# Attention rebuilt on three engines, the conv's patch normed by ScalarE, y normed by ScalarE

### Which function is being tuned?

```python
# layer 0, on x normed over all its positions
scores = einsum("bnqhd,bnkhd->bnqkh", q, k) * scale + bias[:, None]
weights = softmax(scores, axis=-2)
out = einsum("bnqkh,bnkhd->bnqhd", weights, v).reshape(b, n, n, d)
x = x + out @ Wo * sigmoid(xn @ Wg)
# layer 1
xz = xn @ W_in.T
xc, z = split(xz, 2, axis=-1)
xc = silu(depthwise_conv3x3(xc) + conv_b)
y = four_scans(xc)
y = (y - mu) * rsqrt(var + LN_EPS) * ln_w + ln_b
x = x + (y * silu(z)) @ W_out.T
```

### What was edited?

Attention: q is kept as two versions, even and odd heads, with the other head's rows of each pair scaled by zero, and a score multiplies 64 rows at one of two row positions of TensorE, not 128. Bias and maximum are one VectorE operation for each head instead of an add and a reduction for all four. The sigmoid is exp, ln(1 + .) and exp on ScalarE, one step in each of three blocks, in place of exp on ScalarE and an add and a reciprocal in four parts on VectorE; VectorE copies g out of PSUM with a floor of -80. VectorE inverts the sums of a block ahead of the next maximum, not after it. Conv: ScalarE norms the patch, VectorE keeps the four edges; four chunks, not five, are projected ahead of the second pair of taps. Output: ScalarE norms y with a shift that VectorE makes; the order of steps changes on PE and on ScalarE.

```diff
-    q = sb("q", [P, J, HEADS, T])
+    q, scale_of = sb("q", [P, J, 2, T]), sb("scale_of", [P, 2])
...
+        nc.gpsimd.memset(scale_of[:, :], 0.0).then_inc(scale_built, 1)
+        for h in range(HEADS):
+            pool.wait_ge(scale_built, h + 1)
+            nc.gpsimd.memset(scale_of[h * HD:(h + 1) * HD, h % 2:h % 2 + 1], SCALE).then_inc(scale_built, 1)
...
-            wait(pe, biased, count(t, b - 1))
+            wait(pe, topped, count(t, b - 1))
             q0, k0 = row * N + qc * P, row * N
-            for h in range(HEADS):
-                ins = nc.tensor.matmul(S_ps[:, h, :], q[:, t.j, h, q0:q0 + P], k[:, t.j, k0:k0 + N],
-                                       start=True, stop=True)
+            for h in (0, 2, 1, 3):
+                pair = slice(h // 2 * 2 * HD, (h // 2 + 1) * 2 * HD)
+                ins = nc.tensor.matmul(S_ps[:, h, :], q[pair, t.j, h % 2, q0:q0 + P], k[pair, t.j, k0:k0 + N],
+                                       start=True, stop=True, tile_position=(h // 2 * 2 * HD, 0))
...
-            for h in range(HEADS):
-                rows = slice(h * HD, (h + 1) * HD)
-                ins = nc.scalar.activation(q[rows, t.j, h, :], pr_ps[rows, 0, :], ACT.Copy, scale=SCALE)
+            for odd in range(2):
+                ins = nc.scalar.activation(q[:, t.j, odd, :], pr_ps[:, 0, :], ACT.Copy, scale=scale_of[:, odd:odd + 1])
             ins.then_inc(q_copied, 1)
...
-        def exp_g(t):
-            wait(act, g_made, t.upto(1, 1))
-            wait(act, gated_made, t.upto(1, 1 - J))
-            nc.scalar.activation(gate[:, t.j, :], pr_ps[:, 0, :], ACT.Exp, scale=-1.0).then_inc(g_exp, 1)
+        def make_gate(t, stage):
+
+            here = gate[:, t.j, :]
+            if stage == 0:
+                wait(act, g_copied, t.upto(1, 1))
+                nc.scalar.activation(here, here, ACT.Exp, scale=-1.0).then_inc(gate_step, 1)
+            elif stage == 1:
+                wait(act, gate_step, t.upto(3, 1))
+                nc.scalar.activation(here, here, ACT.Ln, bias=1.0).then_inc(gate_step, 1)
+            else:
+                wait(act, gate_step, t.upto(3, 2))
+                nc.scalar.activation(here, here, ACT.Exp, scale=-1.0).then_inc(gate_step, 1)
...
-                if b == 0:
-                    exp_g(t)
+                if b >= 1:
+                    make_gate(t, b - 1)
...
-        def make_gate(t, stage):
-            if stage == 0:
-                wait(dve, g_exp, t.upto(1, 1))
-                nc.vector.tensor_scalar(gate[:, t.j, :], gate[:, t.j, :], 1.0, None, ALU.add).then_inc(gate_step, 1)
-            else:
-                part = slice((stage - 1) * P, stage * P)
-                wait(dve, gate_step, t.upto(1 + T // P, 1))
-                nc.vector.reciprocal(gate[:, t.j, part], gate[:, t.j, part]).then_inc(gate_step, 1)
-
-        def maximum(t, b):
-
+        def copy_g(t):
+            wait(dve, g_made, t.upto(1, 1))
+            wait(dve, gated_made, t.upto(1, 1 - J))
+            nc.vector.tensor_scalar(gate[:, t.j, :], pr_ps[:, 0, :], FLOOR, None, ALU.max).then_inc(g_copied, 1)
+
+        def may_maximum(t, b):
             wait(dve, scored, count(t, b))
             wait(dve, exped, count(t, b - 2))
             wait(dve, lowered, count(t, b - 4))
-            nc.vector.tensor_tensor(S[:, b % 2, :, :], S_ps[:, :, :], bias[:, b % KC, :, :], ALU.add)\
-              .then_inc(biased, 1)
-            wait(dve, biased, count(t, b))
-            nc.vector.tensor_reduce(top[:, b, :], S[:, b % 2, :, :], AX.X, ALU.max).then_inc(topped, 1)
+
+        def maximum(t, b):
+
+            for h in range(HEADS):
+                ins = nc.vector.tensor_tensor_reduce(out=S[:, b % 2, h, :], in0=S_ps[:, h, :], in1=bias[:, b % KC, h, :],
+                                                     scale=1.0, scalar=LOWEST, op0=ALU.add, op1=ALU.max,
+                                                     accum_out=top[:, b, h:h + 1])
+            ins.then_inc(topped, 1)
...
-                if b < BLOCKS - 1:
-                    maximum(t, b + 1)
-                    negate(t, b + 1)
-                elif after:
-                    maximum(after, 0)
-                    negate(after, 0)
+                ahead = (t, b + 1) if b < BLOCKS - 1 else (after, 0) if after else None
+                if ahead:
+                    may_maximum(*ahead)
                 if b >= 1:
                     invert(t, b - 1)
                 elif before:
                     invert(before, BLOCKS - 1)
+                if ahead:
+                    maximum(*ahead)
+                    negate(*ahead)
                 if b >= 2:
                     make_OT(t, b - 2)
                 elif before:
@@ -677,28 +689,24 @@
                     norm(after)
                 if after and b == 1:
                     copy_k(after)
-                if b < 3 and before:
-                    make_gate(before, b + 2)
-                if b == 2:
-                    make_gate(t, 0)
+                if b == 0:
+                    copy_g(t)
                 if b == 0 and before and t.number() != 1:
                     measure(t.moved(-2))
                 if b == 3:
                     if before:
                         make_gated(before)
-                    make_gate(t, 1)
...
+        nc.vector.scalar_tensor_tensor(out=shift[:, :], in0=mean[:, :], scalar=-1.0, in1=rstd[:, :],
+                                       op0=ALU.mult, op1=ALU.mult).then_inc(shift_made, 1)
...
-        def norm(t):
-            wait(dve, raw_loaded, t.upto(16, 16))
-            wait(dve, summed, t.upto(HALVES * SUMS, -HALVES * SUMS))
-            nc.vector.tensor_scalar(patch[:, t.j, :, :], raw[:, :, :], mean[:, :], rstd[:, :], ALU.subtract, ALU.mult)\
-              .then_inc(normed, 1)
+        def close_edges(t):
...
-                    norm(t.next())
+                    close_edges(t.next())
...
-                        project(*after, range(0, 5) if pair == 0 else range(5, XCHUNKS))
+                        project(*after, range(XBANKS) if pair == 0 else range(XBANKS, XCHUNKS))
...
+        def norm(t):
+            wait(act, raw_loaded, t.upto(16, 16))
+            wait(act, summed, t.upto(HALVES * SUMS, -HALVES * SUMS))
+            nc.scalar.activation(patch[:, t.j, :, :], raw[:, :, :], ACT.Identity, scale=rstd[:, :], bias=shift[:, :])\
+              .then_inc(normed, 1)
...
+                if half == 0 and t.next():
+                    norm(t.next())
...
-        def normalize(t):
+        def make_shift(t):
             wait(dve, r_made, t.upto(1, 1))
-            wait(dve, y_turned, t.upto(1, 1 - J))
-            for q in range(Q):
-                ins = nc.vector.tensor_scalar(yn[:, t.j, q, :], y[:, t.j, q, :], mv[:, t.j, q, 0:1], r[:, t.j, q:q + 1],
-                                              ALU.subtract, ALU.mult)
-            ins.then_inc(yn_made, 1)
+            wait(dve, yn_made, t.upto(1, 1 - J))
+            nc.vector.scalar_tensor_tensor(out=shift[:, t.j, :], in0=mv[:, t.j, :, 0], scalar=-1.0, in1=r[:, t.j, :],
+                                           op0=ALU.mult, op1=ALU.mult).then_inc(shift_made, 1)
...
             take_z(t)
+            if back(t, 2):
+                take_out(back(t, 2))
             if back(t, 1):
                 turn_y(back(t, 1))
-            if back(t, 2):
-                take_out(back(t, 2))
...
+        def normalize(t):
+            wait(act, shift_made, t.upto(1, 1))
+            wait(act, y_turned, t.upto(1, 1 - J))
+            for q in range(Q):
+                ins = nc.scalar.activation(yn[:, t.j, q, :], y[:, t.j, q, :], ACT.Identity, scale=r[:, t.j, q:q + 1],
+                                           bias=shift[:, t.j, q:q + 1])
+            ins.then_inc(yn_made, 1)
...
+            if back(t, 2):
+                affine(back(t, 2))
             silu(t)
+            if back(t, 1):
+                normalize(back(t, 1))
             if back(t, 3):
                 store(back(t, 3))
-            if back(t, 1):
-                affine(back(t, 1))
```

More of the change, by code:

```diff
@@ L304, in attention_phase @@
     SCALE = float(C) ** -0.5
+    LOWEST, FLOOR = -3.0e38, -80.0
     sb = lambda name, shape: es.enter_context(nc.sbuf_tensor(f"at_{name}", shape, F32))
@@ L336, in attention_phase @@
         sem, ("normed", "q_made", "k_made", "g_made", "v_made", "out_made"))
-    q_copied, k_copied, g_exp, v_copied = map(sem, ("q_copied", "k_copied", "g_exp", "v_copied"))
+    q_copied, k_copied, g_copied, v_copied = map(sem, ("q_copied", "k_copied", "g_copied", "v_copied"))
+    scale_built = sem("scale_built")
     gate_step, gated_made, x1_made, measured = map(sem, ("gate_step", "gated_made", "x1_made", "measured"))
-    scored, biased, topped, lowered, exped = map(sem, ("scored", "biased", "topped", "lowered", "exped"))
+    scored, topped, lowered, exped = map(sem, ("scored", "topped", "lowered", "exped"))
     inverse_spread = sem("inverse_spread")
@@ L357, in _ @@
```

(59 more changed lines are left out.)

### Where does the old version spend its time?

One profiled execution on the slowest core, in us unless ns is written; L12 is line 12 of the kernel. 1 busy time (PEld: TensorE's weight loads), 2 busy tenths in 40 slices (PEclk: granted clock), 3 DMA queues, 4 the chain that ended last, 5 costly groups with the idle time before them and its releaser, 6 DMA issues. The chain is left out here.

```text
span 27768.6 us, 566793 instructions
## 1 busy us (share of the span) xinstructions
PE 23654.1 (85%) x165188; PEld 18815.5 (68%) x165188; DVE 26333.7 (95%) x26859; ACT 25211.4 (91%) x50927; POOL 23223.6 (84%) x10973
## 2 busy tenths in 40 slices
PE   7999887888888888888888888888888888888877
PEld 4666436777777777777777766766666666666665
DVE  6999888999999999999999999999999999999998
ACT  6777448999999999999999999999999999999963
POOL 2111007999999999999999999999999999999974
PEclk8999999999999999999999999999999999999999
DMA  5111343333333333333333333334434333334356
GB/s 166 39 39 40 99 140 116 120 120 119 119 120 120 119 119 121 119 119 119 120 120 119 126 133 134 133 133 133 134 133 134 133 133 134 133 132 133 133 163 196
DMA packets 1633936, 3414.46 MB, mean 123 GB/s; under 512 B 262497, under 2 KB 854881, under 8 KB 1625577
## 3 DMA queue, kind: packets, MB, share of 16 engines
q1 hardware_dynamic: 1542632, 3210.00, 35.2%
q0 software_dynamic: 23552, 168.85, 1.5%
q10 hardware_dynamic: 67584, 33.56, 0.4%
HBM read 2890.26 MB, written 521.67 MB: 123 GB/s over the span
## 5 line engine op out<-in xcount | busy, mean ns | idle before, releaser
L1392 DVE TENSOR_TENSOR_SCAN sc_h<-sc_dA,sc_h,sc_b_ps 128x512 f32<-128x512 f32 x16256 | 19377.1, 1259 | 145.2 <-ACT sc_dA L1314 85.7
L1242 POOL TENSOR_TENSOR sc_hC<-sc_h,sc_Cb 128x1024 f32<-128x1024 f32 x8192 | 19174.5, 2382 | 255.0 <-DVE sc_h L1392 248.8
L1314 ACT ACTIVATE sc_dA<-sc_dt,sc_A 128x512 f32<-128x512 f32 x16384 | 10677.6, 715 | 0.0
L1325 ACT ACTIVATE sc_bT_s<-sc_duT,sc_BT 128x256 f32<-128x256 f32 x24576 | 10446.9, 502 | 225.1 <-PE sc_b_ps L1478 225.1
L1499 PE MATMUL sc_y_ps<-sc_ident,sc_hC 128*128 128x128 f32 x65536 | 8883.4, 282 | 1.5 <-POOL sc_hC L1242 1.2
L1478 PE MATMUL sc_b_ps<-sc_ident,sc_bT_s 128*128 128x128 f32 x49152 | 6766.0, 278 | 2353.3 <-ACT sc_bT_s L1325 1988.6
L1478 PEld LDWEIGHTS sc_b_ps<-sc_ident,sc_bT_s 128*128 128x128 f32 x49152 | 5383.1, 141 | 4283.0 <-issue 2664.4
L1499 PEld LDWEIGHTS sc_y_ps<-sc_ident,sc_hC 128*128 128x128 f32 x65536 | 7833.6, 147 | 2.2 <-POOL sc_hC L1242 1.6
L1250 POOL TENSOR_TENSOR sc_bT_g<-sc_duT,sc_BT 128x1024 f32<-128x1024 f32 x1024 | 1961.8, 1916 | 0.0
L400 POOL TENSOR_TENSOR at_inverse_wide<-at_inverse,at_ones 128x128 f32<-128x128 f32 x512 | 205.5, 401 | 2075.2 <-DVE at_inverse L634 2075.2
L1490 PE MATMUL sc_f_ps<-sc_xd,sc_by_rows 16*128 16x512 f32 x2048 | 1193.7, 663 | 823.0 <-DVE sc_dt L1362 822.2
(11 more groups left out here) (158 smaller groups left out, 20748.6 us busy)
## 6 DMA issues: line engine op xcount, KB each, us to landing
sc_Cb<-C_scratch SPq DMA_DIRECT2D x4096, 512.0 KB, 3.7
sc_u<-u_scratch SPq DMA_DIRECT2D x512, 512.0 KB, 4.2
y_scratch<-sc_yo SPq DMA_DIRECT2D x512, 512.0 KB, 3.3
sc_yp<-y_scratch SPq DMA_DIRECT2D x256, 512.0 KB, 4.2
u_scratch<-cv_us POOLq DMA_DIRECT2D x32, 2048.0 KB, 7.1
u_scratch<-cv_uc POOLq DMA_DIRECT2D x32, 2048.0 KB, 6.6
ou_ya<-y_scratch SPq DMA_DIRECT2D x128, 512.0 KB, 4.5
ou_yb<-y_scratch SPq DMA_DIRECT2D x128, 512.0 KB, 5.5
```

The source lines that it names most:

```text
L1242: nc.gpsimd.tensor_tensor(hC[:, n % NH, :, :], h[:, n, :, :], Cb[:, piece % NC, n % QS, :].unsqueeze(1).to_broadcast([P, 2, T]), ALU.mult)\
L1314: ins = nc.scalar.activation(dA[:, n % ND, half, :], dt[:, tile.j, half, :], ACT.Exp, scale=A[:, tile.k, half, n:n + 1])
L1325: ins = nc.scalar.activation(bT_s[:, (tile.j * PER_S + at) % 2, c, :], duT[:, tile.j, c, :], ACT.Copy, scale=BT[:, tile.j, c, n:n + 1])
L1392: nc.vector.tensor_tensor_scan(tile.along(h[:, n, half, :]), tile.along(dA[:, n % ND, half, :]), tile.along(b_ps[:, n % 2, half, :]), star ...
```

### How long did it take before?

| what | us |
|---|---|
| median of three runs | 27759.89 |
| the profiled execution, its own time | 27770.18 |
| its span | 27768.6 |
| attention, 1000 to 2000: PE, DVE, ACT, POOL busy | 930.92, 956.64, 729.00, 142.15 |
| conv, 3000 to 3500: PE, DVE, ACT, POOL busy | 390.25, 380.92, 189.60, 13.09 |
| output, 27200 to 27768: PE, DVE, ACT, POOL busy | 412.64, 469.33, 222.76, 262.92 |

### What was predicted before the run?

ScalarE was to bound attention at 4.4 us a block, by its wait for the turned block and copy. Savings of 330 (attention), 210 (conv) and 110 us (output) sum to 650 off 27760: 27110 us, range 26880 to 27400.

### Did it help?

The kernel now needs 2.5% less time.

The kernel after the change takes 27059.68 us (median of 4 runs) against 27763.96 us before (4 runs), a ratio of after to before of 0.9746 with a 95% interval of 0.9729 to 0.9763: 704 us less. Its profiled execution has a span of 27064.5 us.

What follows compares the result with a forecast made beforehand.

Steps and rivals of the forecast that it cites:

- its 4.4 us a block: Attention: expected block time with ScalarE as bound, down from 5.05 us; 0.65 us times 512 blocks, 330 us.
- The size of the fused operation: Attention, VectorE: each of four fused bias-and-maximum operations takes 0.4 to 0.55 us; VectorE falls to about 3.5 us a block.
- The overlap of the row halves: Attention, TensorE: overlapping row halves return up to half of the scores' 1.9 us a block, leaving some 3.8 us.
- ScalarE's loop as the new bound: Attention: ScalarE waits 0.76 us for the turned block, then copies for 1023 ns; this unchanged loop bounds, 4.4 us a block.
- The reciprocals counted as relief: Attention: VectorE loses a 943 ns reciprocal a block; ScalarE loses two q copies, gains two gate steps a tile, about even.
- The conv: Conv: four chunks ahead remove most of VectorE's 14.3 us wait a window, plus the 2546 ns norm; about 13 us, 210 us total.
- The output phase: Output: four norms, about 1.9 us a tile, move from VectorE to ScalarE; a loop remains, 0.9 us back a tile, 110 us.

### Why was the prediction right, and where a step of it was not?

The forecast was 27110 us, 650 less than before; measured were 27059.68 us, 704 less. It is the sum of three phases that run one after another, and the phases can be told apart in the trace: attention 336 us less (forecast 330), conv 248 (forecast 210), output 123 (forecast 110), the scan unchanged within 5 us. The output amount came out by luck, as its cause was another than the forecast named, and attention's in part: its 4.4 us a block was not added up from terms, and two of the steps behind it were off.

**Main cause.** Nearly half of the gain is attention's, and it needs two things at once. Before, a block (128 queries, four heads, 256 keys) took 5.05 us, VectorE was busy 957 us in 1000 and TensorE 931. With VectorE lightened but the scores over 128 rows, and q copied in four parts as before, attention fell only from 2644 to 2564 us: TensorE's own work was 4.63 us a block, and its wait for q 0.28. With the scores over 64 rows but both VectorE's add and reduction and its part of the sigmoid put back, attention took 2639 us, as before, with TensorE idle 18% of the time. (VectorE's load was 4.92 us a block there, 4.83 before, so by estimate up to some 45 us of TensorE's relief is hidden in that run.) Together they give 2308 us. Two engines stood almost equally full, and taking work off either uncovers the other. Most of the rest is order of work: in the conv the fifth chunk of the projection taken out of the taps' way (266 us longer with it put back), and in the output phase the new order with the product ahead of the turn (117 of the 123 us with the norm left on VectorE). Not run alone: the two copies of q in place of four, and the inverse of the sums ahead of the next maximum.

**The size of the fused operation: right for one, too high for the four.** The forecast put it at 0.4 to 0.55 us for a quarter of a block; it took 414 ns and an accumulator read of 83 ns, but each starts about 0.34 us after the one ahead, so four take 1.43 us of VectorE. VectorE fell to 3.16 us a block and not the 3.5 of the forecast, though it also got the copy of g, 0.69 us a tile, which the forecast left out.

**The overlap of the row halves: real, smaller than its bound.** The forecast allowed up to half of 1.91 us a block; 0.78 us came back, the scores taking 1.13 us. The Trainium skill says, on the page "TensorE: Matmul & The Clock Gate", section "Part 3: Packing small matmuls — row/col tiling", that matmuls in different row groups of the array run at the same time; the trace agrees, with 59% of the time for the same scores. TensorE as a whole gained less: its busy time fell from 4.70 to 4.15 us a block, not to the 3.8 of the forecast. In the timelines from 1500 to 2000 us the scores hold TensorE, from their start to the next start, 1.06 us where it was 1.73, but their neighbours take longer: a pair of 128x512 projections ahead of them 0.95 us where it was 0.86, the small matmul behind them 0.26 where it was 0.20.

**ScalarE's loop as the new bound: right, but not alone.** The forecast said that ScalarE's wait for the turned block and its copy form a loop that the change leaves, and put the block at 4.4 us; it takes 4.41, and ScalarE waits 0.77 us a block for the turn, as before (0.76). Two things bear it out: VectorE could take back the separate add and reduction, and go from 72% to 91% busy, for only 40 us; and lightening ScalarE by two steps a tile made the kernel faster. The loop by itself is 4.17 us. The rest of the 4.41 comes from two of a tile's four blocks: 4.71 us where TensorE has a projection ahead of the turn, and 4.55 where ScalarE's copies of q and a step of the sigmoid do not fit into its wait.

**The reciprocals counted as relief: wrong.** The forecast counted the 943 ns reciprocal with the fused maximum as gain on VectorE, and called ScalarE's account about even. With the sigmoid's last two steps alone put back on VectorE the kernel was 48 us faster (27011.53 us): after the change VectorE had 1.25 us a block idle. ScalarE's account was even as a sum (3.68 us busy a block before, 3.64 after), but not block by block: one of the steps shares a block with the copies of q, and that block took 4.55 us with the step and 4.17 without, 49 us in 128 tiles. Either relief of VectorE could be given back by itself, the fused operation for 40 us and the sigmoid for a gain; both together cost all of attention's gain.

**The conv: mechanism right, size too small.** The forecast gave back about 13 us of 14.3 us of waiting and a 2.5 us norm a window, 210 us; 15.5 us a window (64 x 64 positions) came, 248 us. The term that was mis-sized is the wait: "most of" it was all of it, 2.7 us in 800 being left of 150.1. That the fifth chunk of the next projection held the taps, while ScalarE had yet to empty a PSUM bank for it, is shown by a single run: with five chunks, not four, ahead of the taps again the conv took 266 us more than after the change, 18 more than before it. How much of the 248 us the moved norm adds once the wait is gone was not run by itself; VectorE is then full (494 of 500 us), so its 2.5 us times 16 windows, 40 us, is an estimate of it. TensorE's granted clock rose as its waits went, from 0.88 to 0.98 (3000 to 3500 us), but the full engine is now VectorE.

**The output phase: amount right by luck, cause wrong.** The forecast said that the four norms leaving VectorE give 0.9 us a tile. With the norm of y put back on VectorE and only the new order of steps kept, the kernel took 27064.56 us, the same as with it on ScalarE, and the phase 886 us against 880 after and 1003 before. The order is what gained: before, TensorE took the turn of y, which waits for the norm, ahead of the product, which did not need it, and stood 190.6 us in 700; now the product comes first and the norm is made beside it. The loop through turn, affine, gate and product, which the forecast named, is what remains: TensorE now waits for the gate instead, 131.3 us in 700. Waiting is not all of it: TensorE's idle time fell from 2.10 to 1.46 us a tile, and its busy time, for the same products, from 5.67 to 5.25, as its granted clock rose from 0.90 to 1.00. How much the higher clock gave by itself was not isolated.

### What carries over to other kernels?

Where two engines are both over 90% busy, cost the change on each, and expect little from one half of it: here, in attention, lightening TensorE alone gave 5 us, lightening VectorE alone 81, and both 336. Work moved off a full engine is gain only up to the next engine's bound; what goes beyond it costs where it lands. Ask of the receiving engine not whether its sum is even but whether each block has a gap that holds the new step: a wait of 1.18 us took a 0.62 us step of the sigmoid at no cost, but not beside two copies that fill it with 1.24 us. On an engine that runs its steps in fixed order, look at what stands behind a step that waits: putting back one chunk that needs a buffer cost 266 us here, and a product that needed nothing more, moved ahead of a turn that waits for another engine, gave 117 us with no work removed.

### What did the runs show of the hardware?

A VectorE operation on 4 elements a partition took a median of 171 ns and up to 2347 ns in the output phase before. Two timelines of the trace of before, VectorE and then GpSimd:

```profile
27314.91 2.16 DVE L1652 TENSOR_SCALAR ou_var<-ou_mv 128x4 f32<-128x4 f32 x1
```

```profile
27314.70 2.34 POOL L1620 TENSOR_TENSOR ou_y<-ou_ya,ou_yb 128x1024 f32<-128x1024 f32 x1 [3.57 <-DMA ou_yb<-y_scratch]
```

The small operation started 0.21 us into GpSimd's add and ended 0.03 us after it. The Trainium skill, page "SBUF — State Buffer", section "Who interferes with whom", says that VectorE and GpSimd share a pair of ports, and that whoever comes second in a mode that needs it is blocked until the other ends; the trace agrees, with 2.16 us for 171 ns of work. This operation's mean was 964 ns before; it was 171 ns after the change, and 170 ns with the new order and the norm on VectorE. What part of the output phase's gain comes from this was not isolated.

In the output phase the mean granted clock of TensorE was 0.90 before (26950 to 27650 us), a mix of its two levels of 1.2 and 2.4 GHz, when TensorE waited 190.6 us in 700 for the norm, up to 4.7 us at once; it was 1.00 after (26250 to 26950 us), all at the upper level, with 131.3 us of waiting for the gate, up to 2.0 us at once. A product of 128 x 128 took 313 ns before and 275 ns after.
